# Seams of the first pass over the context: maxima merged by halves, fp32r transposes, rounding on GpSimd, other points for loads

## The chip, the cores and the metric

The kernel runs on one core of one Trainium2 chip. The metric is the device time of one launch in microseconds (us), of which several runs are taken; a run covers the span from the first to the last instruction and a small rest around it. The engines are TensorE (PE in the profile, its weight loads PEld), VectorE (DVE), ScalarE (ACT), GpSimd (POOL) and SyncE (SP, which issues most DMAs here).

## The reference, cut to what matters

Four stages, each added to the residual `x` of 1024 tokens by 128 features. The change lies in the first stage, a softmax attention over 6404 context rows; the others (a feed-forward network with a top-k mask, a linear attention whose keys and values are products of the same context, and a mixture of experts) are not touched.

```python
x = x + softmax(layernorm(x) @ ctx.T) @ ctx          # 1024 x 6404 scores, not masked
x = x + ffn_topk(layernorm(x))
x = x + linear_attention(layernorm(x), ctx @ wk, ctx @ wv)
x = x + experts(layernorm(x))
```

## The kernel before, in words

All engines have their instructions written out by hand in one order, and semaphores tie them together. The context is cut into 50 tiles of 128 rows (and a rest of 4 rows); five tiles are a group, so there are ten groups, two to an iteration (slots `u` 0 and 1).

**Opening.** The residual is normalised in two halves of 512 tokens (`ln_together`, L583: ACT squares both halves, then takes for each half logarithm and exponential, L575 and L576, and a square, L581; DVE finishes each half with L854, L860 and L865). ACT then rounds the differences of the first context group to fp32r (`round_diff`, L611, into `c_hi`), rounds the normalised half (`round_y`, L668, into `y_hi`), copies the differences (L616) and rounds the second half. PE's loop over groups (`body`, L1240) begins when the first half of `y_hi` is there; its second block of tokens (m = 1) waits for the second half of the normalisation, and the fifth (m = 4) for the second half of `y_hi`.

**First pass.** For each group PE computes rough scores of eight token blocks m (L1237), and DVE takes their maxima from PSUM (`maxima`, L898, one instruction for a block and group, into `pmax`). Between the blocks PE projects keys and values (L1226) and subtracts the first row of the context (`differ`, L1218); ACT rounds and copies the differences, copies the projections (L630) and sums their squares (L638, eight instructions for two tiles); POOL forms the low parts `c_lo` (L473).

**The seam.** After the last group DVE merges `pmax` to one maximum a token (`row_max`, L904). PE sets two PSUM banks to zero with an fp32 product (L1283) and turns the eight columns of `row_max` into rows with fp32 products against `ident` (L1290). ACT meanwhile starts the root of the square sums (L558 to L560; DVE finishes it in L908 to L912) and then copies each half's row into row 0 of `y_hi` (L684), where it acts as the shift of the softmax. The scores of a half wait for that half's copy.

**Second pass.** For each context tile and each half of the tokens PE computes scores with three products (L1302 to L1304), ACT two exponentials (`exps`, L691 and L692), DVE the low part and the running sum (`tile_half`, L919 and L922), and PE weighs the context with three products (L1309 to L1311). At each group ACT rounds the context rows `cn` to `cn_hi` (L698), POOL forms `cn_lo` (L504), and POOL scales five tiles of keys and values (`scale_kv`, L491 to L498), which needs the root. SP loads a group's parts again (`pass2_loads`, L392 to L401: `w_hi`, `w_lo`, then `cn` into the buffer `c_in`) once PE is done with the scores of the group before. Queues are worked off in order on every engine, so a wait holds all that stands behind it.

Of the kernel before, what the change touches and what calls it, by code (L numbers as in the profile page):

```python
# [19 lines left out]
F32 = mybir.dt.float32  # L20
F32R = mybir.dt.float32r
I32 = mybir.dt.int32
ALU = mybir.AluOpType
# [39 lines left out]
CAUGHT_UP = 13  # L63
IN_RING = 3
# [12 lines left out]
def build(nc, t):  # L77
    ctx = ExitStack()
    with ctx:
# [14 lines left out]
        ones_r = sb("ones_r", [P, P], F32R)  # L94
        eps5 = sb("eps5", [P, 1])
# [43 lines left out]
        row_max = sb("row_max", [P, LT])  # L139
# [96 lines left out]
        consts = sem("consts")  # L236
        centred = sem("centred")
# [122 lines left out]
        def _(sp):  # L360
# [22 lines left out]
            sp.wait_ge(diff_lo, GROUPS + 1 + SLOTS)  # L383
            sp.wait_ge(kvp_ready, VT // 2 + 1 + KVP_CREDIT)
# [7 lines left out]
            def pass2_loads(i, parts=(None, None)):  # L392
                for u in range(SLOTS):
                    sp.wait_ge(s_ready, i * 2 * BODY + 2 * GT * (u + 1))
# [4 lines left out]
                      .then_inc(wt_in[u], 16)  # L399
                    sp.wait_ge(cn_split[u], i + 1)  # L400
# [4 lines left out]
            with sp.Fori(0, EW_AFTER) as i:  # L405
                pass2_loads(i)
            assert EW_AFTER * SLOTS * GC >= N_EW
# [25 lines left out]
        def _(pool):  # L433
# [26 lines left out]
            g.tensor_scalar(ones_r[:], ident[:], 0.0, 1.0, ALU.mult, ALU.add).then_inc(consts, 1)  # L460
            pool.wait_ge(poolc, 3)
# [37 lines left out]

            pool.wait_ge(row_in, 32)  # L500
            pool.wait_ge(kv_scales, 1)
            def pass2_group(i, u):
                pool.wait_ge(cn_high[u], i + 1)
                g.tensor_tensor(cn_lo[:, u, :], cn[:, u, :], cn_hi[:, u, :].bitcast(F32), ALU.subtract)\  # L504
                 .then_inc(cn_split[u], 1)
                scale_kv(bass.ds(i * BODY + u * GT, GT), GT, i * SLOTS + u)
# [9 lines left out]
            with pool.Fori(0, EW_AFTER) as i:  # L516
                for u in range(SLOTS):
                    pass2_group(i, u)
# [18 lines left out]
        def _(act):  # L537
# [45 lines left out]
            def ln_together(k):  # L583
                for j in range(NH):
                    ln_squares(k, j)
                for j in range(NH):
                    ln_root(k, j)
                    ln_root_square(k, j)

# [16 lines left out]
            ln_together(0)  # L606

# [61 lines left out]

            round_diff(c_hi[:, 0:GC], 2)  # L670
            round_y(0)
            copy_diff(0, 2)
# [7 lines left out]
            act.wait_ge(stats, 2 * TILES + 1)  # L680
            rsqrt_start(ssq_r[:], ssq_t[:], ssq[:], eps6, scale=1.0 / P).then_inc(kv_r0, 1)
            for j in range(NH):
                act.wait_ge(shift_ready, j + 1)
                a.activation(y_hi[0:1, half(j)], ps[0:1, 6 + j, :], ACT.Copy, scale=-1.0).then_inc(shift_set, 1)  # L684
# [9 lines left out]
            with act.Fori(0, ITERS) as i:  # L694
                for u in range(SLOTS):
                    act.wait_ge(cn_in[u], i * 16 + 16)
                    act.wait_ge(p_free, i * 2 * BODY + 2 * GT * u + 4)
                    a.activation(cn_hi[:, u, :], cn[:, u, :], ACT.Copy).then_inc(cn_high[u], 1)  # L698
                    for s in range(u * GT, u * GT + GT):
                        for j in range(NH):  # L700
                            exps(slice(0, P), s % 2, j, i * 2 * BODY + 2 * s + j)
# [125 lines left out]
        def _(dve):  # L827
# [49 lines left out]
            link(v.memset(e_sum[:], 0.0))  # L877
            link(v.memset(gate[:], -1.0))
# [15 lines left out]
            def maxima(width, group):  # L894
                for m in range(LT):
# [5 lines left out]
            for group in range(GROUPS):  # L901
                maxima(LC if group == GROUPS - 1 else HC, group)
            dve.wait_ge(pass1_free, GROUPS * LT + 2)
            v.tensor_reduce(row_max[:], pmax[:].rearrange("p g m -> p m g"), AX_X, ALU.max).then_inc(pmax_set, 1)  # L904

            dve.wait_ge(kv_r0, 1)
            dve.wait_ge(mask_set, 1)
            link(v.tensor_scalar(ssq[:], ssq[:], 1.0 / P, EPS6, ALU.mult, ALU.add))  # L908
            link(v.tensor_tensor(ssq_t[:], ssq_t[:], ssq[:], ALU.mult))
            link(v.tensor_scalar(ssq_t[:], ssq_t[:], -0.5, 1.5, ALU.mult, ALU.add))  # L910
            link(v.tensor_tensor(ssq_r[:], ssq_r[:], ssq_t[:], ALU.mult))
            v.tensor_tensor(ssq_r[:, :, 1], ssq_r[:, :, 1], z[:, :, 2 * P], ALU.mult).then_inc(kv_scales, 1)  # L912

# [11 lines left out]
            with dve.Fori(0, ITERS) as i:  # L925
                for s in range(BODY):
                    for j in range(NH):
                        tile_half(slice(0, P), s % 2, j, i * 2 * BODY + 2 * s + j)
            for j in range(NH):
                tile_half(slice(0, VR), 0, j, 2 * VT + j)  # L930
# [250 lines left out]
        def _(pe):  # L1181
# [59 lines left out]
            def body(i, last):  # L1241

                tile = 0
                for u in range(SLOTS):
                    pe.wait_ge(diff_hi, i * SLOTS + u + 1)
                    part = 0
                    for m in range(LT):
# [8 lines left out]
                        if step == "d" and not (last and u == 1):  # L1256
# [24 lines left out]
            pe.wait_ge(diff_copied, GROUPS + 2)  # L1281
            for j in range(NH):
# [333 lines left out]
```

## Time and profile before

| what | us |
|---|---|
| runs (3), median | 360.0 (358.88 to 360.24) |
| the profiled execution | 360.56 |
| its span | 358.7 |
| PE busy in the span | 340.8 (95%) |
| DVE, ACT, POOL busy | 271.3, 238.0, 121.1 |

The profiled execution took 1.86 us more than its span, and 0.56 us more than the median of the runs. Matmuls overlap, so a busy PE isn't a PE at its peak: what counts is the distance between the starts of its instructions. A stage is read from its timeline: which engine starts an instruction late, and what it waited for (in square brackets: idle time, and what ended it).

### The profile page before, as it was taken

The numbers are of one execution on the slowest core, as the hardware profiler recorded it, in microseconds if no ns is written. First come the engines' busy times: TensorE is split into PE (matmuls) and PEld (weight loads), VectorE is DVE, ScalarE is ACT, GpSimd is POOL, SyncE is SP. The second block draws the span as 40 slices with busy tenths as digits, with TensorE's granted clock in tenths as the row PEclk, the third lists the DMA queues.
The fourth block names the chain that finished last, engine by engine and source line by source line (L and its number), as shares of the span: only waits on it lengthen the run. The fifth ranks groups of instructions, "written<-read, shape, count | busy, mean of one in ns | idle before, by whom it ended". The sixth has DMA issues, their size and how long they took to land.

```text
span 358.7 us, 5330 instructions
## 1 busy us (share of the span) xinstructions
PE 340.8 (95%) x1461; PEld 246.3 (69%) x1461; DVE 271.3 (76%) x456; ACT 238.0 (66%) x575; POOL 121.1 (34%) x112
## 2 busy tenths in 40 slices
PE   8999999999999999999999999999997998999994
PEld 5778778756888888888888887644732763767661
DVE  3999999987888988888888899950374886864232
ACT  3998898988878778877878776464346526733220
POOL 5523122217437347296665290000000000006850
PEclk9999999999999999999999999999976989999999
DMA  4121121750303305305113000000000002009901
GB/s 135 37 76 37 37 73 37 251 188 35 110 0 110 110 0 175 104 5 175 70 40 110 9 6 3 0 0 1 2 0 0 2 0 66 1 24 232 221 2 64
DMA packets 10603, 22.83 MB, mean 64 GB/s; under 512 B 2084, under 2 KB 3240, under 8 KB 10584
## 3 DMA queue, kind: packets, MB, share of 16 engines
q1 hardware_dynamic: 10144, 22.44, 20.9%
q10 hardware_dynamic: 440, 0.16, 0.2%
q8 instruction: 8, 0.13, 0.2%
q14 instruction: 11, 0.09, 0.1%
HBM read 15.32 MB, written 0.59 MB: 44 GB/s over the span
## 4 chain that ended last, share of the span: by engine, by line
PE 80%; ACT 10%; DVE 6%; issue 2%; POOL 1%; ACTq 0%; DVEq 0%; POOLq 0%
PE ps L1185 11%; PE ps L1309 7%; PE ps L1310 7%; PE ps L1304 7%; PE ps L1302 6%; PE ps L1303 6%; PE ps L1311 6%; PE ps L1523 4%; PE ps L1237 4%; PE ps L1226 4%; ACT junk L638 4%; PE ps L1340 3%; PE ps L1366 2%; PE ps L1504 2%; PE ps L1502 2%
## 5 line engine op out<-in xcount | busy, mean ns | idle before, releaser
L919 DVE TENSOR_TENSOR e_lo<-ps,e_hi 128x512 fp32r<-128x512 f32 (+1 forms) x102 | 70.0, 686 | 17.2 <-ACT ps L692 17.1
L691 ACT ACTIVATE e_hi<-ps 128x512 fp32r<-128x512 f32 (+1 forms) x102 | 60.6, 595 | 28.8 <-PE ps L1304 28.2
L922 DVE TENSOR_TENSOR e_sum<-ps,e_sum 128x512 f32<-128x512 f32 (+1 forms) x102 | 69.4, 681 | 0.0
L898 DVE TENSOR_REDUCE pmax<-ps 128x1 f32<-128x640 f32 (+1 forms) x80 | 61.9, 822 | 2.0 <-PE ps L1237 1.6
L692 ACT ACTIVATE ps<-ps 128x512 f32<-128x512 f32 (+1 forms) x102 | 60.7, 595 | 0.0
L533 POOL TENSOR_TENSOR e<-z 128x512 f32<-128x512 f32 x15 | 19.0, 1290 | 114.8 <-DMA z<-share_rows 110.7
L1237 PE MATMUL ps<-c_hi,y_hi 128*128 (+2 forms) x160 | 48.9, 387 | 3.8 <-ACT c_hi L611 2.3
L1304 PE MATMUL ps<-y_hi,w_lo 128*128 128x512 f32 x102 | 40.7, 399 | 0.0
L1302 PE MATMUL ps<-y_hi,w_hi 128*128 128x512 f32 x102 | 40.4, 396 | 0.0
L1303 PE MATMUL ps<-y_lo,w_hi 128*128 128x512 f32 x102 | 40.2, 394 | 0.0
L1309 PE MATMUL ps<-e_hi,cn_hi 128*128 128x512 f32 x100 | 39.7, 397 | 0.3 <-DVE e_lo L919 0.2
L1310 PE MATMUL ps<-e_lo,cn_hi 128*128 128x512 f32 x100 | 39.7, 397 | 0.0
L1311 PE MATMUL ps<-e_hi,cn_lo 128*128 128x512 f32 x100 | 38.8, 388 | 0.0
L1237 PEld LDWEIGHTS ps<-c_hi,y_hi 128*128 128x128 f32 x160 | 27.4, 188 | 15.4 <-DVE pmax L898 5.8
L504 POOL TENSOR_TENSOR cn_lo<-c_in,cn_hi 128x640 fp32r<-128x640 f32 x10 | 15.8, 1576 | 62.3 <-ACT cn_hi L698 62.3
L638 ACT ACTIVATE junk<-z 128x128 f32 (+1 forms) x102 | 30.2, 300 | 2.0
L1226 PE MATMUL ps<-w_kv,c_in 128*128 128x256 f32 x102 | 30.8, 383 | 0.0
L473 POOL TENSOR_TENSOR c_lo<-e,c_hi 128x640 f32 (+1 forms) x11 | 16.0, 1458 | 40.5 <-ACT e L616 40.5
L1130 DVE TENSOR_TENSOR z<-ps,c_in 128x512 f32<-128x512 f32 x16 | 11.0, 691 | 21.5 <-PE ps L1504 17.3
L799 ACT ACTIVATE c_in<-ps 128x512 f32<-128x512 f32 x18 | 10.6, 596 | 21.8 <-PE ps L1504 21.8
L1302 PEld LDWEIGHTS ps<-y_hi,w_hi 128*128 128x128 f32 x102 | 19.1, 188 | 5.1 <-issue 0.5
L1309 PEld LDWEIGHTS ps<-e_hi,cn_hi 128*128 128x128 f32 x100 | 18.7, 187 | 5.7 <-DVE e_lo L919 1.2
(231 smaller groups left out, 632.2 us busy)
## 6 DMA issues: line engine op xcount, KB each, us to landing
z<-share_rows SPq DMA_DIRECT2D x16, 256.0 KB, 7.7
c_in<-in_ctxT SPq DMA_DIRECT2D x10, 320.0 KB, 2.9
w_hi<-c_hi SPq DMA_DIRECT2D x10, 320.0 KB, 2.5
w_lo<-c_lo SPq DMA_DIRECT2D x10, 320.0 KB, 3.0
c_in<-in_ctx SPq DMA_DIRECT2D x10, 320.0 KB, 3.4
wm<-in_wmT SPq DMA_DIRECT2D x1, 768.0 KB, 5.0
wp<-in_wpT SPq DMA_DIRECT2D x1, 768.0 KB, 6.1
e<-in_e_win SPq DMA_DIRECT2D x1, 576.0 KB, 3.8
```

Source lines behind the costliest of these rows:

```text
L691: a.activation(e_hi[rows, buf, half(j)], bank, ACT.Exp)
L692: a.activation(bank, bank, ACT.Exp).then_inc(e_ready, 1)
L898: v.tensor_reduce(pmax[:, group, m:m + 1], ps[:, bank:bank + 2, 0:width], AX_XY, ALU.max)\
L919: v.tensor_tensor(e_lo[rows, buf, half(j)], bank, e_hi[rows, buf, half(j)].bitcast(F32), ALU.subtract).then_inc(p_ready, 1)
L922: v.tensor_tensor(e_sum[rows, half(j)], bank, e_sum[rows, half(j)], ALU.add)\
L1237: ins = mm(ps[:, bank + b, 0:width], w, c_hi[:, bass.ds(col, width)], start=True, stop=True)
L1302: mm(out, hi, y_hi[:, half(j)], start=True, stop=False)
L1303: mm(out, hi, y_lo[:, half(j)], start=False, stop=False)
L1304: mm(out, lo, y_hi[:, half(j)], start=False, stop=True).then_inc(s_ready, 1)
L1309: mm(out, hi, e_hi[rows, buf, half(j)], start=False, stop=False)
L1310: mm(out, hi, e_lo[rows, buf, half(j)], start=False, stop=False)
L1311: mm(out, lo, e_hi[rows, buf, half(j)], start=False, stop=stop).then_inc(p_free, 1)
```

## The change

It has seven parts. (1) ACT's opening is reordered: `round_diff` of the first group comes after the first half's normalisation and ahead of the second half's logarithm, and the first `round_y` ahead of the second half's last square. (2) The two PSUM banks are set to zero by fp32r products of a zeroed `e_lo` within the last group's blocks m = 4 and 5, in the place of the differences that this group doesn't need; DVE zeroes `e_lo` in the opening. (3) `row_max` is merged in two parts of four token blocks, the first between blocks m = 3 and m = 4 of the last group. (4) The turning products are fp32r, against a rounded identity `ident_r` that POOL writes in the opening. (5) The root of the square sums is taken, on ACT and on DVE, behind the first four tiles (`STARTED`) of the second pass. (6) `cn_hi` is rounded by POOL (`split_keys`), for the first two groups ahead of POOL's wait for the root. (7) SP's first loads for the second pass wait only for the parts they read: `w_hi` and `w_lo` for the low parts of their own group, `cn` for the projections that still read its buffer.

```diff
@@ SP
             def pass2_loads(i, parts=(None, None)):
                 for u in range(SLOTS):
-                    sp.wait_ge(s_ready, i * 2 * BODY + 2 * GT * (u + 1))
+                    if i == 0:
+                        sp.wait_ge(diff_lo, SLOTS + 2 + u)
+                    else:
+                        sp.wait_ge(s_ready, i * 2 * BODY + 2 * GT * (u + 1))
...
+                    if i == 0:
+                        sp.wait_ge(kvp_ready, (ITERS - 1) * PAIRS + (3, PAIRS)[u] + 1 + KVP_CREDIT)
                     sp.wait_ge(cn_split[u], i + 1)
@@ GpSimd
+            g.tensor_copy(ident_r[:], ident[:]).then_inc(ident_rounded, 1)
...
+            def split_keys(i, u):
+                pool.wait_ge(cn_in[u], i * 16 + 16)
+                pool.wait_ge(p_free, i * 2 * BODY + 2 * GT * u + 4)
+                g.tensor_copy(cn_hi[:, u, :], cn[:, u, :]).then_inc(cn_high[u], 1)
...
+            for u in range(SLOTS):
+                split_keys(0, u)
             pool.wait_ge(row_in, 32)
             pool.wait_ge(kv_scales, 1)
@@ ScalarE
-            ln_together(0)
...
+            for j in range(NH):
+                ln_squares(0, j)
+            ln_root(0, 0)
+            ln_root_square(0, 0)
             round_diff(c_hi[:, 0:GC], 2)
+            ln_root(0, 1)
             round_y(0)
+            ln_root_square(0, 1)
             copy_diff(0, 2)
             round_y(1)
...
-            act.wait_ge(stats, 2 * TILES + 1)
-            rsqrt_start(ssq_r[:], ssq_t[:], ssq[:], eps6, scale=1.0 / P).then_inc(kv_r0, 1)
...
-                    a.activation(cn_hi[:, u, :], cn[:, u, :], ACT.Copy).then_inc(cn_high[u], 1)
...
+            exps_of(0, range(0, STARTED))
+            act.wait_ge(stats, 2 * TILES + 1)
+            rsqrt_start(ssq_r[:], ssq_t[:], ssq[:], eps6, scale=1.0 / P).then_inc(kv_r0, 1)
+            exps_of(0, range(STARTED, BODY))
@@ VectorE
+            v.tensor_scalar(e_lo[:, 1, :], e_sum[:], 0.0, None, ALU.mult).then_inc(zeroed, 1)
...
+            for j in range(NH):
+                tokens = range(j * LT // NH, (j + 1) * LT // NH)
+                maxima(LC, GROUPS - 1, tokens)
+                dve.wait_ge(pass1_free, (GROUPS - 1) * LT + tokens[-1] + 1 + 2)
+                v.tensor_reduce(row_max[:, tokens[0]:tokens[-1] + 1],
+                                pmax[:, :, tokens[0]:tokens[-1] + 1].rearrange("p g m -> p m g"), AX_X, ALU.max).then_inc(pmax_set, 1)
@@ TensorE
-                        if step == "d" and not (last and u == 1):
+                        if step == "d" and last and u == 1:
+                            pe.wait_ge(diff_copied, GROUPS + 2)
+                            pe.wait_ge(zeroed, 1)
+                            mm(ps[:, m, :], ones_r[:], e_lo[:, 1, half(m - 4)], start=True, stop=False)
...
-            for j in range(NH):
-                mm(ps[:, 4 + j, :], center[:], e_sum[:, half(j)], start=True, stop=False)
-            pe.wait_ge(kvp_free[0], 3 * ITERS + 1)
-            pe.wait_ge(kvp_free[1], 2 * ITERS + 2)
-            pe.wait_ge(pmax_set, 1)
...
-                ins = mm(ps[0:1, 6 + j, col:col + P], row_max[:, m:m + 1], ident[:], start=True, stop=True)
+                if col == 0:
+                    pe.wait_ge(kvp_free[1 - j], (2 * ITERS + 2, 3 * ITERS + 1)[j])
+                    pe.wait_ge(pmax_set, j + 1)
+                ins = mm(ps[0:1, 7 - j, col:col + P], row_max[:, m:m + 1], ident_r[:], start=True, stop=True)
```

ACT's queue in the opening, from the first half's logarithm to the second half's rounding, before:

```order
L575 ACTIVATE z<-ps,eps 128x512
L576 ACTIVATE z<-z 128x512
L581 ACTIVATE z<-z 128x512
L575 ACTIVATE z<-ps,eps 128x512
L576 ACTIVATE z<-z 128x512
L581 ACTIVATE z<-z 128x512
L611 ACTIVATE c_hi<-ps,ident 128x640
L668 ACTIVATE y_hi<-y 128x512
L616 ACTIVATE e<-ps,ident 128x640
L668 ACTIVATE y_hi<-y 128x512
```

The same stretch of ACT's queue in the change:

```order
L598 ACTIVATE z<-ps,eps 128x512
L599 ACTIVATE z<-z 128x512
L604 ACTIVATE z<-z 128x512
L625 ACTIVATE c_hi<-ps,ident 128x640
L598 ACTIVATE z<-ps,eps 128x512
L599 ACTIVATE z<-z 128x512
L682 ACTIVATE y_hi<-y 128x512
L604 ACTIVATE z<-z 128x512
L630 ACTIVATE e<-ps,ident 128x640
L682 ACTIVATE y_hi<-y 128x512
```

The rounding of the differences moved ahead of the second half's three instructions, and the first half's rounding ahead of the last of them.

PE's queue from the last group's fourth block to the first scores, before:

```order
L1226 MATMUL ps<-w_kv,c_in 128x256
L1237 MATMUL ps<-c_hi,y_hi 128x322 x8
L1283 MATMUL ps<-e_sum,center 128x512 x2
L1290 MATMUL ps<-ident,row_max 1x128 x8
L1302 MATMUL ps<-y_hi,w_hi 128x512
```

The same stretch of PE's queue in the change:

```order
L1255 MATMUL ps<-w_kv,c_in 128x256
L1266 MATMUL ps<-c_hi,y_hi 128x322 x2
L1288 MATMUL ps<-e_lo,ones_r 128x512
L1266 MATMUL ps<-c_hi,y_hi 128x322 x2
L1288 MATMUL ps<-e_lo,ones_r 128x512
L1266 MATMUL ps<-c_hi,y_hi 128x322 x4
L1320 MATMUL ps<-ident_r,row_max 1x128 x8
L1332 MATMUL ps<-y_hi,w_hi 128x512
```

The zeroing moved in between the rough scores, so that the turning products follow the last of them directly.

DVE's queue at the seam, from the last maxima on, before:

```order
L898 TENSOR_REDUCE pmax<-ps 128x1 x80
L904 TENSOR_REDUCE row_max<-pmax 128x8
L908 TENSOR_SCALAR ssq<-ssq 128x102
L909 TENSOR_TENSOR ssq_t<-ssq_t,ssq 128x102
L910 TENSOR_SCALAR ssq_t<-ssq_t 128x102
L911 TENSOR_TENSOR ssq_r<-ssq_r,ssq_t 128x102
L912 TENSOR_TENSOR ssq_r<-ssq_r,z 128x51
```

The same place of DVE's queue in the change, up to the first tile of the second pass:

```order
L920 TENSOR_REDUCE pmax<-ps 128x1 x76
L929 TENSOR_REDUCE row_max<-pmax 128x4
L920 TENSOR_REDUCE pmax<-ps 128x1 x4
L929 TENSOR_REDUCE row_max<-pmax 128x4
L936 TENSOR_TENSOR e_lo<-ps,e_hi 128x512
L939 TENSOR_TENSOR e_sum<-ps,e_sum 128x512
```

One merge became two, and the five instructions on `ssq` now stand behind eight halves (four tiles) of the second pass.

## Rows read from the trace of the kernel before

**Rows 1.** Windows, second pass: length, busy PE, PEld, DVE, ACT, POOL, clock, DMA, GB/s.
```profile
123.00:223.00 100.00, 100.00 (x430) 80.38 (x429) 89.08 (x145) 78.78 (x150) 57.08 (x43) 1.00 0.20 68
```

**Rows 2.** Timeline of PE at the seam: start us, us, engine, line, operation.
```profile
76.59 1.88 PE L1283 MATMUL ps<-e_sum,center 128*128 128x512 f32 x4
...
78.40 1.91 PE L1290 MATMUL ps<-ident,row_max 128*1 128x128 f32 x16
...
80.24 0.50 PE L1302 MATMUL ps<-y_hi,w_hi 128*128 128x512 f32 x1
...
80.82 0.40 PE L1304 MATMUL ps<-y_hi,w_lo 128*128 128x512 f32 x1
...
84.70 0.50 PE L1309 MATMUL ps<-e_hi,cn_hi 128*128 128x512 f32 x1 [0.24 <-DVE e_lo L919]
```

**Rows 3.** Timeline of ACT at the seam.
```profile
77.86 0.38 ACT L558 ACTIVATE ssq_r<-ssq,eps 128x102 f32<-128x102 f32 x1
...
79.47 0.59 ACT L684 ACTIVATE y_hi<-ps 1x512 fp32r<-1x512 f32 x1 [0.60 <-PE ps L1290]
...
80.90 0.74 ACT L698 ACTIVATE cn_hi<-c_in 128x640 fp32r<-128x640 f32 x1
...
81.55 0.58 ACT L691 ACTIVATE e_hi<-ps 128x512 fp32r<-128x512 f32 x1
```

**Rows 4.** Timeline of DVE at the seam.
```profile
77.66 0.29 DVE L904 TENSOR_REDUCE row_max<-pmax 128x8 f32<-128x80 f32 x1
...
80.01 0.26 DVE L912 TENSOR_TENSOR ssq_r<-ssq_r,z 128x51 f32<-128x51 f32 x1
```

**Rows 5.** Timeline of ACT in the opening and the first group.
```profile
11.19 0.63 ACT L581 ACTIVATE z<-z 128x512 f32<-128x512 f32 x1
11.73 0.78 ACT L611 ACTIVATE c_hi<-ps,ident 128x640 fp32r<-128x640 f32 x1
12.41 0.62 ACT L668 ACTIVATE y_hi<-y 128x512 fp32r<-128x512 f32 x1
12.93 0.78 ACT L616 ACTIVATE e<-ps,ident 128x640 f32<-128x640 f32 x1
13.76 0.63 ACT L668 ACTIVATE y_hi<-y 128x512 fp32r<-128x512 f32 x1
...
18.50 0.80 ACT L611 ACTIVATE c_hi<-ps,ident 128x640 f32 x1 [0.16 <-PE ps L1218]
```

**Rows 6.** Timeline of DVE and PE in the opening.
```profile
8.56 1.24 PE L1218 MATMUL ps<-c_in,minus_c 128*128 128x320 f32 x4
...
9.88 2.98 PE L1185 MATMUL ps<-ones_r 128*128 128x128 f32 x24
...
12.25 0.75 DVE L860 SCALAR_TENSOR_TENSOR z<-ps,eps,z 128x512 f32<-128x512 f32 x1
```

**Rows 7.** Timeline of DVE and PE in one tile of the second pass.
```profile
97.19 0.68 DVE L919 TENSOR_TENSOR e_lo<-ps,e_hi 128x512 fp32r<-128x512 f32 x1
...
98.77 0.39 PE L1309 MATMUL ps<-e_hi,cn_hi 128*128 128x512 f32 x1
...
98.78 0.69 DVE L919 TENSOR_TENSOR e_lo<-ps,e_hi 128x512 fp32r<-128x512 f32 x1 [0.31 <-ACT ps L692]
```

**Rows 8.** Timeline of POOL, first group of the second pass, its first and last instruction.
```profile
81.72 1.57 POOL L504 TENSOR_TENSOR cn_lo<-c_in,cn_hi 128x640 fp32r<-128x640 f32 x1 [8.79 <-ACT cn_hi L698]
...
87.35 1.47 POOL L498 TENSOR_TENSOR z<-z,beta_r 128x640 f32 x1 [0.19 <-POOL z L495]
```

**Rows 9.** DMA issues: operation, count, KB each, median us from issue to landing.
```profile
c_in<-in_ctxT SPq DMA_DIRECT2D x10, 320.0 KB, 2.9
...
c_in<-in_ctx SPq DMA_DIRECT2D x10, 320.0 KB, 3.4
```

**Rows 10.** Timeline of POOL and PE at the start.
```profile
2.63 0.46 POOL L447 TENSOR_TENSOR center<-ident,mean_w 128x128 f32<-128x128 f32 x1
...
3.96 2.82 PE L1185 MATMUL ps<-x,center 128*128 128x512 f32 x4
```

More of the change, by code:

```diff
@@ L63 @@
 CAUGHT_UP = 13
+STARTED = 4
 IN_RING = 3
@@ L94, in build @@
         ones_r = sb("ones_r", [P, P], F32R)
+        ident_r = sb("ident_r", [P, P], F32R)
         eps5 = sb("eps5", [P, 1])
@@ L236, in build @@
         consts = sem("consts")
+        ident_rounded = sem("ident_rounded")
+        zeroed = sem("zeroed")
         centred = sem("centred")
@@ L403, in pass2_loads @@
                         load_expert_part(parts[u])
-            with sp.Fori(0, EW_AFTER) as i:
+            for i in range(EW_AFTER):
                 pass2_loads(i)
+            sp.wait_ge(diff_lo, GROUPS + 1 + SLOTS)
             assert EW_AFTER * SLOTS * GC >= N_EW
@@ L514, in split_expert_part @@
                 g.tensor_tensor(c_lo[:, cols], e_raw, c_hi[:, cols].bitcast(F32), ALU.subtract).then_inc(expert_split, 1)
-            with pool.Fori(0, EW_AFTER) as i:
+            for u in range(SLOTS):
+                pass2_group(0, u, False)
+            with pool.Fori(1, EW_AFTER) as i:
                 for u in range(SLOTS):
@@ L679, in _ @@
             body(ITERS - 1, True)
-            act.wait_ge(stats, 2 * TILES + 1)
-            rsqrt_start(ssq_r[:], ssq_t[:], ssq[:], eps6, scale=1.0 / P).then_inc(kv_r0, 1)
             for j in range(NH):
                 act.wait_ge(shift_ready, j + 1)
-                a.activation(y_hi[0:1, half(j)], ps[0:1, 6 + j, :], ACT.Copy, scale=-1.0).then_inc(shift_set, 1)
+                a.activation(y_hi[0:1, half(j)], ps[0:1, 7 - j, :], ACT.Copy, scale=-1.0).then_inc(shift_set, 1)
             def exps(rows, buf, j, unit):
@@ L892, in _, with maxima @@
                 layer_norm(0, j)
-            def maxima(width, group):
-                for m in range(LT):
+            def maxima(width, group, tokens):
+                for m in tokens:
                     dve.wait_ge(pass1, group * LT + m + 1)
@@ L899, in maxima @@
                      .then_inc(pass1_free, 1)
[L901 to L912, printed above, removed]
+            for group in range(GROUPS - 1):
+                maxima(HC, group, range(LT))
+            for j in range(NH):
+                tokens = range(j * LT // NH, (j + 1) * LT // NH)
[3 more added lines that the diff above has]
+                                pmax[:, :, tokens[0]:tokens[-1] + 1].rearrange("p g m -> p m g"), AX_X, ALU.max).then_inc(pmax_set, 1)
             def tile_half(rows, buf, j, unit):
@@ L923, in tile_half, with tile_halves @@
                  .then_inc(e_free, 1)
-            with dve.Fori(0, ITERS) as i:
-                for s in range(BODY):
+            def tile_halves(i, tiles):
+                for s in tiles:
                     for j in range(NH):
                         tile_half(slice(0, P), s % 2, j, i * 2 * BODY + 2 * s + j)
+            tile_halves(0, range(0, STARTED))
+            dve.wait_ge(kv_r0, 1)
+            dve.wait_ge(mask_set, 1)
+            link(v.tensor_scalar(ssq[:], ssq[:], 1.0 / P, EPS6, ALU.mult, ALU.add))
+            link(v.tensor_tensor(ssq_t[:], ssq_t[:], ssq[:], ALU.mult))
+            link(v.tensor_scalar(ssq_t[:], ssq_t[:], -0.5, 1.5, ALU.mult, ALU.add))
+            link(v.tensor_tensor(ssq_r[:], ssq_r[:], ssq_t[:], ALU.mult))
+            v.tensor_tensor(ssq_r[:, :, 1], ssq_r[:, :, 1], z[:, :, 2 * P], ALU.mult).then_inc(kv_scales, 1)
+            tile_halves(0, range(STARTED, BODY))
+            with dve.Fori(1, ITERS) as i:
+                tile_halves(i, range(BODY))
             for j in range(NH):
```

37 lines of the change are left out of this document (16 added, 21 removed).

## The prediction

> **What bounds the kernel now.** I read the windows first. In the second pass PE is busy for all of 100 us, with 430 products, one every 0.2326 us [rows 1]. So the second pass lasts as long as its products do, a tile of twelve takes 2.79 us, and an earlier start of it is an earlier end of the kernel, one to one, as long as no new wait opens inside it. What the change can give therefore lies in the seam, from the last rough scores to the first product with context rows that runs without a wait behind it (84.70), and in the opening, which everything follows.
>
> The timeline of PE at the seam comes next [rows 2]: two fp32 products that only zero banks take 1.88 us from 76.59 on, the eight turning products 1.91 us from 78.40 on, and the first scores start at 80.24. ACT's timeline [rows 3] shows what it does meanwhile: its square sums are over when the root begins at 77.86, it then idles 0.60 us for PE's turned maxima, copies the first half's shift at 79.47, and PE starts 0.18 us after that copy ends (79.47 + 0.59 = 80.06). The first scores are done at 80.82 + 0.40 = 81.22, but the first exponential starts at 81.55, since the rounding of context rows (0.74 from 80.90) stands ahead of it in ACT's queue. DVE [rows 4] merges the maxima at 77.66, without a gap behind the last of them, and ends the root at 80.01 + 0.26 = 80.27.
>
> **The change, part by part**
>
> *Seam, first half (parts 2 to 5).* The zeroing leaves the path: its fp32r products stand between rough scores that wait for DVE's maxima anyway, so I cost them at nothing; without that cover they would be two products of 0.23. The first half's maxima are merged four blocks early, and its four turning products come straight behind the last rough scores, at about 76.6. Priced by the nearest fp32r products of 128 columns, 2.98 / 24 = 0.124 us [rows 6], they take 0.5 us; by the old ones at most 1.91 / 2 = 0.96 [rows 2]. Either way they end before ACT's square sums do (77.86). So ACT is late next: with the root out of its way it copies the shift from 77.86 to 78.45, and PE starts scores at 78.63 instead of 80.24: **1.61 us gained**. With the rounding on POOL (part 6), the exponential follows the scores at once instead of 0.33 later: **0.3 us more**. From there to 84.70 runs a chain of exponentials, low parts and sums that the change leaves alone, so the whole 1.9 arrives there.
>
> *Seam, second half.* The first merge (0.29 for eight columns [rows 4], so 0.15 to 0.29 for four; I take 0.2) goes into DVE's unbroken row of maxima and delays the last of them. Second half: 77.66 + 0.2, merge 0.2, turning 0.5, copy 0.59, 0.18 to PE: 79.3. The first half's three products run from 78.63 for 0.58 + 0.23 = 0.81, to 79.4. The second half is there in time, with little to spare.
>
> *Opening (part 1).* Rounding `c_hi` earlier holds ACT for 0.68 (11.73 to 12.41), rounding the first half for 0.52 (12.41 to 12.93) [rows 5], both now ahead of the second half's last square. About 0.1 comes back, since that square no longer stands right behind the exponential that it reads. It ended at 11.82 and would end near 12.9; DVE's next step on that half, at 12.25 before [rows 6], waits for it and starts near 12.95, 0.7 late, and so does the second half's rounding, 13.76 before. PE's first rough scores come earlier by some 0.6, but its second block waits for the whole normalisation, so this buys nothing. ACT's order then carries the 0.7 to the second `c_hi`, at 18.50 before. There ACT idled 0.16, and another 0.1 lies in the overlap of two instructions in a row (11.73 + 0.78 against 12.41), so about **0.45 us is lost** for all of the first pass. Bounds: 0.7 lost, if nothing is caught up; 0.6 gained, if the earlier first block were what counts. I take 0.45, since the wait of the second block is in the code.
>
> *Root behind four tiles (part 5).* ACT's three instructions end before 79.47 - 0.60 = 78.87 and DVE's five by 80.27, so these five take up to 1.40. Within a tile [rows 7] DVE idles 0.31, and the second half's low part ends at 97.87, 0.90 before PE takes it at 98.77. So PE stalls once, for 1.40 - 0.31 - 0.90 = **0.2 us lost**. Bounds: nothing, and all 1.40.
>
> *POOL (parts 4 and 6).* Rounding costs POOL at most as much as its subtraction, 1.57 [rows 8]; `ident_r` lies in POOL's constants, long before its use. The risk is that the scaling of keys and values now waits for the later root, and the rounding for the third group stands behind two scalings. PE takes the fourth tile's second half at 84.70 - 1.25 + 3 x 2.79 = 91.8, DVE has its sums by then, the root ends by 93.2; two scalings of 88.82 - 83.29 = 5.5, then 3.1 for rounding and subtracting: 107.4. PE needs it ten tiles after its first tile, whose first half lies three products before 84.70: 84.0 - 1.25 + 27.9 = 110.6. Covered by 3.2 us; were it not, PE would stand still by the shortfall.
>
> *Loads (part 7).* SP's first two `w_hi`, `w_lo` and `cn` leave before the last projections end instead of after them. A load of `cn` takes 3.4 us [rows 9]; the path above takes no gain from it and, since nothing is queued later than before, no loss. SP's new wait for the projections holds only the second slot's loads, which PE needs five tiles later.
>
> **Sum**, against the profiled execution's own time: 360.56 - 1.61 - 0.3 + 0.45 + 0.2 = 360.56 - 1.25 = 359.3. That execution lies 0.56 above the median of the runs (360.0), so on that scale I forecast **358.8 us**, 0.35% less. A measurement of this kernel can tell about 0.5%, 1.8 us, from no change, so this is most likely within it.
>
> **A rule against the zeroing.** In the trace POOL forms `center` from 2.63 to 3.09, and PE's first product with it starts at 3.96 [rows 10]: a reserve of 0.87. DVE's added zeroing of 1024 columns starts about when `center` does; at DVE's 0.68 for 512 columns [rows 7] it takes at most 1.36. If it held POOL back for all of that, `center` would end at 4.45 and everything 0.5 later. The Trainium skill, SBUF — State Buffer, section Who interferes with whom, says that GpSimd and VectorE share a pair of ports, which an instruction of VectorE in a 2-port mode or one of GpSimd takes for its whole length while the other is blocked. By that rule the sum would be -0.75 where DVE gets there first, and -1.25 where POOL does. POOL's start at 2.63 is no later than DVE's can be, so I keep -1.25.
>
> **Rivals**
>
> - *The opening costs nothing or gains.* For: PE really starts 0.6 earlier. Against: the second block's wait. It gives -1.7 to -2.3, around 358.1; chance 0.28.
> - *The root stalls the second pass in full.* If PE's reserve of 0.90 isn't there so early, since DVE is still catching up after the start, PE loses 1.40 instead of 0.2: -0.05, 359.95; chance 0.11.
> - *The second half decides the seam* (the halves don't do what they are for). If turning still takes 0.96, the second half's scores start some 0.35 late: -0.9, 359.1; chance 0.07.
> - *POOL is held in the opening* (the rule above): -0.75, 359.25; chance 0.05.
> - *Slower: ACT waits for the first difference.* `c_hi` now stands ahead of the second half's logarithm, and waits for a PE difference that ended at 8.56 + 1.24 = 9.80 [rows 6], just when ACT comes to it; before, ACT came at 11.73 with 1.9 us to spare. All of ACT's opening is queued behind that wait. PE's difference needs the first group's load, which takes 2.9 [rows 9]. From 9.80 on, each us of delay is a us of the kernel; past 11.05 it is slower than before. A load twice as long, with no reserve, gives -1.25 + 2.9: 361.65. Against: in the trace PE went into the difference straight from other work. Chance 0.06.
>
> **How the numbers follow.** My forecast has the remaining 0.43. Faster by over 0.5% (under 358.2) comes from the larger part of the opening's rival, 0.20, and the scatter of the forecast (the three runs lie 1.4 apart), 0.07: 0.27. Slower by over 0.5% needs the last rival's far end or scatter: 0.04. The rest, 0.69, is within. The range reaches down to the opening's best case (-2.3) and the root costing nothing, 357.4, less a little for scatter: 357.2; up to the fully stalled root with scatter, 360.4. It leaves out most of the slower rival and the far ends.
>
> **What would show it.** Right: PE's first scores near 79.1 (78.63 + 0.45), and no turning product after 79; the first exponential right behind the first scores; ACT's second `c_hi` near 18.95; PE's second block near 14.5 instead of right after the first; one gap of about 0.2 on PE five tiles into the second pass; POOL idle before its third rounding's use. Wrong: square sums that end on ACT at 77.86 or earlier (opening free), gaps on PE at the third group (POOL late), a `c_hi` in the opening that waits for PE long after 9.9, or first scores that wait for the second copy.

## The result, and the profile after

| | before | after |
|---|---|---|
| median of 20 runs each, us | 360.35 (358.77 to 361.81) | 359.18 (357.35 to 361.03) |
| ratio, 95% interval | | 0.9962 (0.9945 to 0.9979) |
| the profiled execution, its span | 360.56, 358.7 | 358.38, 356.5 |

The ratio is a gain of 1.4 us, between 0.8 and 2.0. The two profiled spans differ by more, 2.2, and not all of that is the change. In the execution of after, PE's first fp32 products took longer, so that the first half's last square on ACT started at 10.19 (9.29 before): 0.90 later. That isn't the change: PE's first product of `z` with `mean_w` starts at 6.84 before, at 7.75 after, and in the variants below at 6.39 to 7.91, early and late with either order on ACT. Behind the second pass the same instructions took 1.7 less (133.6 instead of 135.3), where the granted clock of 263 to 285 was 0.92 instead of 0.77, a difference that the variants below show among themselves with the same work there (133.6 to 137.1). Executions of one variant that took over 1.5% longer than its fastest (362.35 and 362.71) are left out of its ratio. So the comparison is made between three marks inside the execution: **S**, the start of that square; **K**, the start of ACT's last copy of projections; and **C**, the start of the second half's first product with context rows (84.70 before [rows 2]). PE's first product with the running sum (`e_sum,mean_w`) ends the second pass; from C to it, it was 138.65 before and 138.68 after.

S and K in the timeline of ACT before, and between them the copy that stands ahead of the second `c_hi` (18.50 in [rows 5]):

```profile
9.29 0.63 ACT L581 ACTIVATE z<-z 128x512 f32<-128x512 f32 x1
...
17.76 0.58 ACT L630 ACTIVATE z<-ps 128x512 f32 x1
...
75.88 0.57 ACT L630 ACTIVATE z<-ps 128x512 f32<-128x512 f32 x1
```

| us | before | after |
|---|---|---|
| S to the second `c_hi` | 9.21 | 9.96 |
| S to K | 66.59 | 67.35 |
| K to first copy of the shift | 3.59 | 1.85 |
| K to first scores | 4.36 | 2.64 |
| K to first exponential | 5.67 | 3.59 |
| K to C | 8.82 | 6.65 |
| S to C | 75.41 | 74.00 |
| S to the running-sum product | 214.06 | 212.68 |

The opening lost 0.76, the seam gained 2.17, and the second pass kept all but 0.03 of it: 1.38 in sum, which is what the runs show.

Timeline of PE at the seam, after (it answers to [rows 2]):

```profile
78.11 0.56 PE L1266 MATMUL ps<-c_hi,y_hi 128*128 128x322 f32 x2 [0.17 <-DVE pmax L920]
78.51 0.40 PE L1320 MATMUL ps<-ident_r,row_max 128*1 128x128 f32 x4
79.95 0.40 PE L1320 MATMUL ps<-ident_r,row_max 128*1 128x128 f32 x4 [1.03 <-DVE row_max L929]
80.18 0.44 PE L1332 MATMUL ps<-y_hi,w_hi 128*128 128x512 f32 x1
80.46 0.40 PE L1333 MATMUL ps<-y_lo,w_hi 128*128 128x512 f32 x1
80.69 0.40 PE L1334 MATMUL ps<-y_hi,w_lo 128*128 128x512 f32 x1
81.11 0.47 PE L1332 MATMUL ps<-y_hi,w_hi 128*128 128x512 f32 x1
...
84.19 0.50 PE L1339 MATMUL ps<-e_hi,cn_hi 128*128 128x512 f32 x1
```

Timeline of ACT at the seam, after ([rows 3]):

```profile
77.54 0.57 ACT L644 ACTIVATE z<-ps 128x512 f32<-128x512 f32 x1
...
79.30 0.19 ACT L652 ACTIVATION_READ_ACCUMULATOR junk<-z 128x1 f32 x1
79.39 0.57 ACT L702 ACTIVATE y_hi<-ps 1x512 fp32r<-1x512 f32 x1
80.38 0.59 ACT L702 ACTIVATE y_hi<-ps 1x512 fp32r<-1x512 f32 x1 [0.42 <-PE ps L1320]
81.13 0.60 ACT L709 ACTIVATE e_hi<-ps 128x512 fp32r<-128x512 f32 x1 [0.16 <-PE ps L1334]
```

Timeline of DVE at the seam, after ([rows 4]):

```profile
76.36 0.23 DVE L929 TENSOR_REDUCE row_max<-pmax 128x4 fp32r<-128x40 f32 x1
76.50 3.04 DVE L920 TENSOR_REDUCE pmax<-ps 128x1 f32<-128x644 f32 x4
79.57 0.23 DVE L929 TENSOR_REDUCE row_max<-pmax 128x4 fp32r<-128x40 f32 x1
82.25 0.69 DVE L936 TENSOR_TENSOR e_lo<-ps,e_hi 128x512 fp32r<-128x512 f32 x1 [2.45 <-ACT ps L710]
```

The first half's row is turned at 78.51, while ACT still squares. ACT goes from its last sum into the first copy with no idle time, so ACT is the one that ends last there, as the missing bracket behind 79.39 shows. The second half's merge comes right behind the last maximum; its scores start at 81.11, 0.2 later than PE could have begun them behind the first half's three, but the first exponential needs only the first half's and runs from 81.13.

Timeline of ACT in the opening, after ([rows 5]):

```profile
10.19 0.63 ACT L604 ACTIVATE z<-z 128x512 f32<-128x512 f32 x1
10.75 0.80 ACT L625 ACTIVATE c_hi<-ps,ident 128x640 fp32r<-128x640 f32 x1
...
12.15 0.63 ACT L599 ACTIVATE z<-z 128x512 f32<-128x512 f32 x1
12.69 0.61 ACT L682 ACTIVATE y_hi<-y 128x512 fp32r<-128x512 f32 x1
13.21 0.61 ACT L604 ACTIVATE z<-z 128x512 f32<-128x512 f32 x1
...
15.44 0.63 ACT L682 ACTIVATE y_hi<-y 128x512 fp32r<-128x512 f32 x1 [0.93 <-DVE y L886]
...
19.44 0.58 ACT L644 ACTIVATE z<-ps 128x512 f32 x1
20.15 0.80 ACT L625 ACTIVATE c_hi<-ps,ident 128x640 f32 x1
```

Timeline of DVE in the opening, after ([rows 6]):

```profile
12.82 0.75 DVE L875 SCALAR_TENSOR_TENSOR y<-ps,y_scale,z 128x512 f32<-128x512 f32 x1 [0.36 <-ACT z L599]
13.93 0.75 DVE L881 SCALAR_TENSOR_TENSOR z<-ps,eps,z 128x512 f32<-128x512 f32 x1 [0.36 <-ACT z L604]
```

Before, DVE worked on both halves without a gap; these lines of before stand on either side of its 12.25 in [rows 6]:

```profile
11.47 0.75 DVE L854 SCALAR_TENSOR_TENSOR y<-ps,y_scale,z 128x512 f32<-128x512 f32 x1
...
13.04 0.69 DVE L865 SCALAR_TENSOR_TENSOR y<-z,y 128x512 f32<-128x512 f32 x1
```

Now it waits twice for ACT, 0.36 for the exponential and 0.36 for the square.

### The profile page after: what moved, and what is told of

Read it like the earlier page. It is cut to its first block, busy times and chain, and to the rows that moved or that the text cites. A ratio compares the mean times of both kernels' runs of the same rounds, so it can differ in the third digit from the quotient of the medians.

```text
span 356.5 us, 5249 instructions
## 1 busy us (share of the span) xinstructions
PE 336.8 (94%) x1451; PEld 245.1 (69%) x1451; DVE 271.9 (76%) x458; ACT 231.3 (65%) x565; POOL 128.5 (36%) x123
## 4 chain that ended last, share of the span: by engine, by line
PE 81%; ACT 10%; DVE 6%; issue 2%; ACTq 0%; POOL 0%; POOLq 0%; DVEq 0%
PE ps L1214 12%; PE ps L1339 7%; PE ps L1334 7%; PE ps L1332 7%; PE ps L1340 7%; PE ps L1333 7%; PE ps L1341 7%; PE ps L1553 4%; PE ps L1255 4%; PE ps L1266 4%; ACT junk L652 4%; PE ps L1370 3%; PE ps L1396 2%; PE ps L1534 2%; PE ps L1532 2%; PE ps L1533 2%
## 5 line engine op out<-in xcount | busy, mean ns | idle before, releaser
L1334 PEld LDWEIGHTS ps<-y_hi,w_lo 128*128 128x128 f32 x102 | 19.1, 188 | 4.7
```

The lines of the kernel that those rows point to most:

```text
L1334: mm(out, lo, y_hi[:, half(j)], start=False, stop=True).then_inc(s_ready, 1)
```

## The experiments

All are the changed kernel with an edit, unless said otherwise. Three of them were measured in five rounds; of the others there is one execution each, and their times are not compared, only the marks inside them. Parts 4 and 7 were not undone, so what they give by themselves is not shown. The yardstick of the expectations is S to C. The marks of each, in us (the gain or loss of a seam is read from K to C, of the opening from S to K):

| kernel | S to K | K to first copy | K to first exp. | K to C | S to C |
|---|---|---|---|---|---|
| before | 66.59 | 3.59 | 5.67 | 8.82 | 75.41 |
| after | 67.35 | 1.85 | 3.59 | 6.65 | 74.00 |
| old opening | 66.60 | 1.86 | 3.61 | 6.67 | 73.27 |
| new opening alone | 67.36 | 3.59 | 5.65 | 8.80 | 76.16 |
| zeroing later | 67.32 | 1.85 | 3.59 | 6.65 | 73.97 |
| old opening, zeroing later | 66.63 | 1.86 | 4.41 | 7.74 | 74.37 |
| both merges at the end | 67.56 | 2.60 | 4.30 | 7.36 | 74.92 |
| root at the seam | 67.32 | 2.91 | 4.59 | 8.07 | 75.39 |
| rounding on ACT | 67.36 | 1.85 | 3.96 | 6.98 | 74.34 |
| fp32 zeroing at the seam | 67.30 | 3.15 | 4.85 | 7.91 | 75.21 |
| only `c_hi` moved | 67.78 | 1.86 | 3.59 | 6.66 | 74.44 |
| only `y_hi` moved | 68.34 | 1.86 | 3.60 | 6.66 | 75.00 |
| root at the seam, rounding on ACT | 67.31 | 2.91 | 4.63 | 8.74 | 76.05 |

**The opening: undone, and alone.** My theory A: the new order on ACT costs about 0.7 and everything else gains. Its rivals: B, the added zeroing is what makes the opening late; C, the new order gains. Undone:

```diff
-            ln_root(0, 0)
-            ln_root_square(0, 0)
+            for j in range(NH):
+                ln_root(0, j)
+                ln_root_square(0, j)
             round_diff(c_hi[:, 0:GC], 2)
-            ln_root(0, 1)
             round_y(0)
-            ln_root_square(0, 1)
```

> The change with ACT's opening in the old order (part 1 undone). Theory A (the seam gives about 2.0 us, the reordered opening takes about 0.7 back): from the first half's last square of the opening to the second half's first context product 73.3 to 73.4 us (before 75.41, the change 74.00); time 0.65 us below the change, 2.0 below before, ratio about 0.9945. Theory B (the order of the opening costs nothing; the late start of the changed kernel comes from DVE's zeroing, which holds GpSimd): 74.0 us, the time of the change. Theory C (the reordered opening gains, as it lets PE begin earlier): over 74.0, slower than the change.

S to K is back at 66.60, the seam keeps its gain, and C comes 73.27 from S: as theory A says, and against B (74.0) and theory C (later than after). Five rounds: median 357.8, ratio to the kernel before 0.9907 (0.9876 to 0.9939). That is faster than both kernels. By the marks it should gain 2.1 of the kernel before; the runs say 2.2 to 4.5, a little more than the marks account for.

The new opening put alone into the kernel before (the same lines, the other way round):

> The kernel before with ACT's opening in the new order and nothing else. Theory A: from the first half's last square to the second c_hi 9.9 to 10.0 us (before 9.21), to the second half's first context product 76.0 to 76.1 (before 75.41); 0.65 us slower than before, ratio about 1.002. Theory B: 75.4, ratio 1.000. Theory C: under 75.4, faster than before.

S to K 67.36, the seam as before, C at 76.16. Five rounds: 361.07, ratio 1.0002 (0.9977 to 1.0028), an interval that holds both the 0.65 expected and nothing; the marks decide, with 0.75. This kernel has no zeroing in its opening, and still its first product of `z` with `mean_w` starts at 7.83, later than after (7.75) and than with the old order and the zeroing (6.41).

**The zeroing moved behind the centring of the weights**, with the new opening and with the old one:

```diff
-            v.tensor_scalar(e_lo[:, 1, :], e_sum[:], 0.0, None, ALU.mult).then_inc(zeroed, 1)
...
+            v.tensor_scalar(e_lo[:, 1, :], e_sum[:], 0.0, None, ALU.mult).then_inc(zeroed, 1)
```

> The change with DVE's zeroing of e_lo placed behind the centring of the weights. GpSimd's copy for minus_c takes 0.29 again instead of 0.72. Theory A: the first half's last square starts at 9.3 or at 10.2, as the clock of the execution has it, and the 74.00 us from there to the second half's first context product stay. Theory B: it starts at 9.3, because the zeroing was what made it late.

> The change with ACT's opening in the old order and DVE's zeroing of e_lo placed behind the centring of the weights, where DVE idled. Theory A: as the change with the old opening alone, 2.0 us below before, since GpSimd's delay in the opening is covered. Theory B: another 0.4 to 0.9 us less than that, because GpSimd's constants and PE's first products come earlier.

POOL's rows of after, at the start,

```profile
2.62 0.46 POOL L455 TENSOR_TENSOR center<-ident,mean_w 128x128 f32<-128x128 f32 x1
3.01 0.64 POOL L456 MEMSET y_scale<- 1x1 f32 x1
3.05 0.72 POOL L457 COPY minus_c<-ident 128x128 f32<-128x128 f32 x1
```

and DVE's zeroing beside them:

```profile
2.66 0.96 DVE L899 TENSOR_SCALAR e_lo<-e_sum 128x1024 fp32r<-128x1024 f32 x1
```

With the zeroing moved, POOL's last two take 0.09 and 0.28, and the zeroing, now at 8.06 with POOL idle, takes 0.69. So each engine holds the other: `center` holds the zeroing (0.96 instead of 0.69), and the zeroing holds POOL's next two. The Trainium skill, SBUF — State Buffer, section Who interferes with whom, says that whichever of the two issues first gets the shared ports for its whole instruction; the rows agree: 2.62 came ahead of 2.66, and the `minus_c` copy ended at 3.77, behind the zeroing's 3.62.

S to C, 73.97 against 74.00, can't decide about B, since the zeroing stands ahead of S. S itself came at 9.73, neither the 9.3 of B nor one of the two starts that I had given A. What decides is the rows ahead of S in all thirteen kernels. PE's first product with `center` starts at 3.82 to 3.99 in the eight that have the zeroing at its place, and at 3.96 to 4.07 in the five that don't; S comes at 8.83 to 10.25 in the eight and at 9.29 to 10.35 in the five. So B is refuted: the zeroing costs nothing on the path. S comes 2.44 or 2.45 behind the first product of `z` with `mean_w` in every one of them, so what moves S is PE's pace up to that product.

The second of these kernels reached the seam as early as the old opening does, but C came 1.1 later. Windows of PE there (length, busy PE, PEld, DVE, ACT, POOL, clock, DMA, GB/s):

```profile
78.00:80.00 2.00, 0.96 (x10) 0.80 (x9) 1.21 (x3) 1.41 (x8) 1.81 (x2) 0.86 0.51 197
80.00:82.00 2.00, 2.00 (x5) 1.53 (x5) 0.00 (x0) 1.19 (x3) 1.81 (x3) 0.50 0.00 0
```

The granted clock fell to 0.50, the lower of its two levels, behind PE's wait of 1.04 for the second merge, and the scores came 0.43 apart instead of 0.23. After and the old opening have the same wait (1.03) and kept a clock of 1.00. Its five rounds: 358.7 (median of all nine executions), ratio 0.9932 (0.9905 to 0.9958). That is not faster than the old opening with the zeroing in place (0.9876 to 0.9939), so nothing speaks for B here either.

**The merges by halves undone:**

```diff
+            maxima(LC, GROUPS - 1, range(LT))
             for j in range(NH):
                 tokens = range(j * LT // NH, (j + 1) * LT // NH)
-                maxima(LC, GROUPS - 1, tokens)
-                dve.wait_ge(pass1_free, (GROUPS - 1) * LT + tokens[-1] + 1 + 2)
+                dve.wait_ge(pass1_free, GROUPS * LT + 2)
```

> One part undone: both halves of row_max are merged behind all maxima, not the first between the last group's fourth and fifth block. Yardstick: from the start of the first half's last square in the opening to the second half's first context product, 75.41 before and 74.00 after. A (merging by halves lets PE turn the first half before ACT has ended its square sums): without it the first merge ends at 79.57 instead of long before, PE needs 0.15 and 0.40 to turn it, and the first copy starts at 80.1 instead of 79.4; the yardstick comes to 74.6 to 74.8, and the first copy shows a wait for PE of about 0.7. B (the root out of ACT's way does it all): the copy still starts right behind the square sums, 74.0.

The first copy waits 0.66 for PE and starts 2.60 behind K, which is 80.14 on the clock of after: as A says (80.1). From K to C it is 7.36, 0.71 more than after. From S to C it is 0.92 more, over the 0.8 expected; the other 0.21 was already there when DVE began the third group's maxima (18.59 from S, 18.38 after), seven groups ahead of the edited place, so it isn't the edit's.

**The root back at the seam** (both lines on ACT ahead of the copies, the five on DVE behind the merges):

```diff
+            act.wait_ge(stats, 2 * TILES + 1)
+            rsqrt_start(ssq_r[:], ssq_t[:], ssq[:], eps6, scale=1.0 / P).then_inc(kv_r0, 1)
...
-            tile_halves(0, range(0, STARTED))
```

> One part undone: the root of the square sums is taken at the seam again, on ACT ahead of both copies, on DVE behind both merges. A (ACT's three instructions stand on the path): they take about 1.0, all of it arrives, yardstick 75.0 instead of 74.00; DVE's five end by 81.1, before the first difference (82.25), and cost nothing. B (ACT's idle 0.42 and 0.16 behind the first copy take in a part): 74.4 to 74.5. In both the second pass behind the seam takes as long as after, 138.6 to 138.7 to the running-sum product, since the root put behind four tiles cost 0.03 there.

The first copy and the first exponential come 1.06 and 1.00 later, as A says, but C comes 1.42 later (75.39 from S, where A had 75.0). The missing 0.42 is on DVE, timeline of this kernel:

```profile
80.34 0.35 DVE L949 TENSOR_SCALAR ssq<-ssq 128x102 f32<-128x102 f32 x1 [0.78 <-ACT ssq_t L583]
80.73 0.72 DVE L950 TENSOR_TENSOR ssq_t<-ssq_t,ssq 128x102 f32<-128x102 f32 x1
81.48 0.22 DVE L951 TENSOR_SCALAR ssq_t<-ssq_t 128x102 f32<-128x102 f32 x1
81.73 1.52 DVE L952 TENSOR_TENSOR ssq_r<-ssq_r,ssq_t 128x102 f32<-128x102 f32 x1
83.28 0.26 DVE L953 TENSOR_TENSOR ssq_r<-ssq_r,z 128x51 f32<-128x51 f32 x1
83.45 0.68 DVE L936 TENSOR_TENSOR e_lo<-ps,e_hi 128x512 fp32r<-128x512 f32 x1
```

and on POOL:

```profile
79.08 1.54 POOL L517 TENSOR_TENSOR cn_lo<-c_in,cn_hi 128x640 fp32r<-128x640 f32 x1 [0.18 <-POOL cn_hi L514]
80.61 0.72 POOL L514 CAST cn_hi<-c_in 128x640 fp32r<-128x640 f32 x1
81.51 1.61 POOL L517 TENSOR_TENSOR cn_lo<-c_in,cn_hi 128x640 fp32r<-128x640 f32 x1 [0.19 <-POOL cn_hi L514]
```

DVE's two products of two SBUF tiles, 0.27 each in other places, end just behind POOL's cast (81.33) and subtraction (83.12). The instruction with one input ahead of them took 0.35 instead of 0.22 and ended just behind POOL's first subtraction (80.62); the one between them took its usual 0.22, but started at 81.48, when POOL had nothing running. So I formed a second theory, that POOL holds DVE, and tested it.

**Root at the seam and rounding on ACT** (the edits of this and of the next experiment together), so that POOL is idle there until the root is done:

> Two parts undone together: the root at the seam and cn_hi rounded on ACT. With the root alone undone, DVE's five instructions took from 80.34 to 83.54, 3.2, beside POOL's two of 0.72 and 1.61, and the first difference waited for them: 75.39 on the yardstick (after 74.00). A (DVE is held by POOL while POOL rounds and subtracts at the seam): with POOL still idle there the five take 1.1 to 1.4 again, as they did before; ACT's rounding falls into its wait of 0.64 for the first scores; the yardstick comes to 74.95 to 75.1, earlier than with one part undone. B (the five are slow for another reason, or the rounding adds its 0.34): 75.4 to 75.75.

DVE's timeline of this kernel:

```profile
79.76 0.22 DVE L950 TENSOR_SCALAR ssq<-ssq 128x102 f32<-128x102 f32 x1 [0.78 <-ACT ssq_t L579]
80.01 0.27 DVE L951 TENSOR_TENSOR ssq_t<-ssq_t,ssq 128x102 f32<-128x102 f32 x1
80.31 0.22 DVE L952 TENSOR_SCALAR ssq_t<-ssq_t 128x102 f32<-128x102 f32 x1
80.56 0.27 DVE L953 TENSOR_TENSOR ssq_r<-ssq_r,ssq_t 128x102 f32<-128x102 f32 x1
80.86 0.26 DVE L954 TENSOR_TENSOR ssq_r<-ssq_r,z 128x51 f32<-128x51 f32 x1
```

The five take 1.36 instead of 3.2, and the first exponential comes where it did with one part undone (4.63 against 4.59). So far A. The time to C is no test here: it is 8.74, and 76.05 from S, past both A (to 75.1) and B (to 75.75), but the granted clock was 0.78, 0.50 and 0.87 from 80 to 86, and the scores came 0.43 apart. The Trainium skill, SBUF — State Buffer, section Who interferes with whom, says that a VectorE instruction with two SBUF inputs contends with a GpSimd instruction that reads SBUF. The pair of kernels agrees with that (0.72 and 1.52 beside POOL, 0.27 and 0.27 without it).

**Rounding on ACT:**

```diff
-                g.tensor_copy(cn_hi[:, u, :], cn[:, u, :]).then_inc(cn_high[u], 1)
...
+                        a.activation(cn_hi[:, u, :], cn[:, u, :], ACT.Copy).then_inc(cn_high[u], 1)
```

> One part undone: ACT rounds cn_hi again, ahead of the first exponential of each group, and POOL only subtracts. A (ACT's queue is what the first exponential waits behind): the second copy ends at 80.97, rounding takes 0.7, and the first exponential starts at 81.65 instead of 81.13; yardstick 74.3 to 74.5 instead of 74.00, and the first exponential shows no wait for PE. B (the low part of the context, or DVE, is late next, so the exponential has room): 74.0 to 74.1. Behind the seam nothing changes in either, since ACT idles within each tile.

The first exponential comes 0.37 later, where 0.52 was expected, without a wait for PE, and C 0.33 later (74.34 from S): A, the size expected.

**The zeroing by fp32 products, at its old place:**

```diff
-            v.tensor_scalar(e_lo[:, 1, :], e_sum[:], 0.0, None, ALU.mult).then_inc(zeroed, 1)
...
-                            mm(ps[:, m, :], ones_r[:], e_lo[:, 1, half(m - 4)], start=True, stop=False)
...
+            for j in range(NH):
+                mm(ps[:, 4 + j, :], center[:], e_sum[:, half(j)], start=True, stop=False)
```

> One part undone: the two banks are set to zero by fp32 products between the last rough scores and the turning products again, and DVE zeroes nothing in the opening. A (they stand on the path in full since the merge by halves made the turning wait for nothing else): PE ends the rough scores at 78.5, zeroes until 80.2 to 80.4, turns until 80.7 to 80.9, and ACT's first copy, ready at 79.4, waits 1.3 to 1.5; yardstick 75.2 to 75.5 instead of 74.00. B (they lie beside ACT's square sums): they cover only up to 0.9 of it, and the yardstick comes to 74.5 to 74.7. Either way POOL's constants in the opening, minus_c above all, take their old 0.3 instead of 0.7.

ACT's first copy waits 1.20 for PE, 0.1 under the size expected, and K to C is 1.26 longer (75.21 from S): A; the copy for `minus_c` takes 0.28 again.

**Which of the two moves in the opening costs:** only `c_hi` moved, and only the first `y_hi`:

```diff
             ln_root(0, 1)
+            ln_root_square(0, 1)
             round_y(0)
-            ln_root_square(0, 1)
```

> The change, but of ACT's opening only c_hi is moved (ahead of the second half's logarithm); the first y_hi is rounded behind the second half's last square as before. Yardstick again from the start of the first half's last square: to the second c_hi 9.21 before, 9.96 after, 9.22 with the old opening in the change; to the second half's first context product 74.00 after, 73.27 with the old opening. A (in the old opening DVE works through both halves without a gap, so whatever ACT's logarithm and exponential are late holds DVE's first instruction on the second half, and nothing is caught up behind it): c_hi takes 0.69 of ACT, the exponential ends 0.36 behind DVE, and the second c_hi comes to 9.55 to 9.65, the context product to 73.55 to 73.7. B (the working of the prediction: only the last square counts, which would end 0.15 behind DVE, and 0.26 is caught up): 9.2 and 73.3.

```diff
-            round_diff(c_hi[:, 0:GC], 2)
             ln_root(0, 1)
             round_y(0)
             ln_root_square(0, 1)
+            round_diff(c_hi[:, 0:GC], 2)
```

> The change, but of ACT's opening only the first rounding of y_hi is moved (ahead of the second half's last square); c_hi stays behind that square. A: the rounding waits for DVE's first half, which ends about 0.4 after ACT's exponential, and takes 0.52; the last square then ends about 0.5 behind DVE, which waits for it: second c_hi (in the opening's order now the rounding's successor) at 9.6 to 9.8, context product at 73.7 to 73.85. B (only ACT's own 0.52 counts, and it is caught up): 9.2 and 73.3.

Both missed. In the first, DVE waits 0.36 for the exponential, as A has it; but then its last instruction on the half, at 13.04, takes 1.47 instead of 0.69, beside POOL's low part (DVE, then POOL):

```profile
13.04 1.47 DVE L886 SCALAR_TENSOR_TENSOR y<-z,y 128x512 f32<-128x512 f32 x1
```

```profile
12.69 1.27 POOL L487 TENSOR_TENSOR y_lo<-y,y_hi 128x512 fp32r<-128x512 f32 x1 [5.82 <-ACT y_hi L682]
```

The second `c_hi` is at 10.41, 0.8 behind the 9.6 expected, and that is the 0.78 of this hold. In the old order DVE is first by 0.06 (13.04 against 13.10 in the trace of before), and the low part is the one that waits (1.76 instead of 1.28). With both moves, DVE comes to this instruction at 14.71, just behind the low part's end (13.38 + 1.28 = 14.66), and neither is held. In the second, the rounding waits 0.42 for DVE and the square comes 0.62 late for DVE, as A has it; but `c_hi`, now at 13.60, holds PE's first scores until 14.62, and the granted clock of 14 to 18 is 0.63 and 0.52. The second `c_hi` is at 10.92, where 9.6 to 9.8 was expected, and K comes 1.7 later than with the old opening, of which I can't say how much is the clock. Neither move is worth having; together they cost less (0.75) than either did alone (1.18 and 1.74), in one execution each.

## Why the prediction was right, and where a step missed

The time (358.8 forecast, 359.18 measured) and the sign came out, and so did the sum between the marks: 1.25 forecast, 1.38 measured. How close the sum came is luck in part: the seam gave 0.26 and the root 0.17 more than forecast, and the opening took 0.31 more. The 0.38 between the two times is mostly the base, 360.0 in three runs and 360.35 in twenty.

- **Seam, first half (1.61 and 0.3): held, 0.26 too small.** First scores 1.72 earlier from K, then 0.36 up to the first exponential and 0.09 up to C. The step "ACT is late next" is the row at 79.39 without idle time. The 0.11 more on the first scores comes from the copy starting directly behind the last sum, where the root had started about 0.1 later. Undone one at a time, the parts cost 0.71 (merges), 1.42 (root, with 0.42 of it DVE held by POOL), 0.33 (rounding) and 1.26 (zeroing), 3.7 in sum for a gain of 2.17: merges, root and zeroing stand side by side before the first copy, and the full gain needs all three. The fp32r turning has no run of its own; an estimate from rows is small for this half: four fp32 products take 1.91 / 2 = 0.96 [rows 2] and would end at 79.47 instead of 78.91, 0.08 behind ACT's start of the copy.
- **Seam, second half: nearly.** I had it in time by 0.1; it is 0.2 late (81.11), and hidden behind ACT. Its turning ran until 80.35, which is 79.45 with S where before had it, so the sign "no turning product after 79" failed, by 0.3 for the opening's larger loss and by 0.1 to 0.2 for the rest.
- **Opening (0.45 lost): the failed step.** DVE's step on the second half came 0.78 late from S, where I had 0.7: held. But "there ACT idled 0.16, and another 0.1 lies in the overlap" is wrong. Without the idle, in after, the copy at 19.44 and `c_hi` at 20.15 lie 0.71 apart; before, 0.74 (17.76 to 18.50). The reserve was 0.03, not 0.26. Behind it ACT has none: each later `c_hi` of the first pass is 0.74 to 0.77 later than before, and so is K (0.76). The bound of the text, 0.7 "if nothing is caught up", was the case, with 0.76.
- **Root behind four tiles (0.2 lost): 0.03.** The mechanism fits, in the predicted place; PE's one stretched step after:

```profile
95.24 0.39 PE L1341 MATMUL ps<-e_hi,cn_lo 128*128 128x512 f32 x1
95.47 0.43 PE L1339 MATMUL ps<-e_hi,cn_hi 128*128 128x512 f32 x1
95.74 0.39 PE L1340 MATMUL ps<-e_lo,cn_hi 128*128 128x512 f32 x1
```

  0.27 between starts instead of 0.23. DVE's five held its queue from 92.21 to 93.47, 1.26 and not 1.40; against the reserves of 0.31 and 0.90 that leaves 0.05. I had taken the upper bound for the five.
- **POOL:** the third group's rounding and subtraction end at 107.48 (I had 107.4), and PE doesn't wait. What I didn't see is that POOL's work at the seam would hold DVE's root, were it still there: parts 5 and 6 need each other.
- **The rule against the zeroing:** its premise is seen in the rows (0.64 and 0.72 on POOL, 0.96 instead of 0.69 on DVE), its price isn't paid, as POOL's `center` was first by 0.04.
- **The rivals:** the opening gained nothing; the root didn't stall in full; the second half doesn't decide; ACT's `c_hi` at 10.75 follows the square without a wait for PE. PE's first rough scores did come 0.62 earlier (3.57 from S, 4.19 before) and bought nothing, as the second block waited 0.80 for DVE.
- **The range:** its lower end adds up to 357.5 (360.0 - 2.3 - 0.2), not 357.4; nothing hangs on it.

## What to carry to other kernels

Idle time that a row shows before an instruction is a reserve only if the same two instructions stand closer together elsewhere: compare the distance of starts with and without the wait, before anything is called caught up. Where three engines arrive at one point together, the one that stays sets the time, so parts undone singly add up to more than the change; what each gives alone was not run. And an engine that idles isn't free if its work holds another: POOL's rounding and subtraction made DVE's products of two SBUF tiles take 0.72 and 1.52 instead of 0.27, so work moved to POOL has to be checked against such DVE instructions beside it, and which of the two is held turned on 0.06 us in the opening.

## What the runs showed of the hardware

PE ran the opening's fp32 products of `x` with `center` at two paces, 0.85 or 0.43 between starts, and went over to the faster one at another product in different executions (the first product of `z` with `mean_w` came from 6.39 to 7.91), while the granted clock's column read 1.00. That is a factor of two, as between the fp32r products at a granted clock of 0.50 and of 1.00 (0.43 and 0.23); what decides it stays open. A wait of PE of 1.03 to 1.27 us at the seam was followed by a granted clock of 0.50 in two of the ten profiled kernels that have it, at a cost of about 1.1 in the one that can be compared (7.74 against 6.67 from K to C), and by none in the other eight; what decides it stays open.

DVE and POOL held each other in both directions. DVE's instruction `y<-z,y` (two SBUF tiles) and POOL's low part of `y` (the same) take 0.69 and 1.28 alone. With DVE first by 0.06, POOL's took 1.76; with POOL first by 0.35, DVE's took 1.47.
